# A two-layer decoder: the context similarity inside the second attention's pipeline, and its common row in bf16 parts

**Profile.** The page is one execution under the profiler, slowest core; times in us unless marked ns, Lnnn a source line. Parts: engine busy times, 40 slices in busy tenths (PEclk is TensorE's granted clock), DMA queues, the critical chain, the costliest instruction groups (busy, mean ns, idle before and its releaser), DMA issues. The chain is left out here.

```text
span 1131.0 us, 24967 instructions; the slowest of 8 cores (1124.1 to 1131.0 us)
## 1 busy us (share of the span) xinstructions
PE 986.8 (87%) x9652; PEld 663.5 (59%) x9722; DVE 767.3 (68%) x1553; ACT 648.2 (57%) x1422; POOL 363.0 (32%) x637
## 2 busy tenths in 40 slices
PE   3999976899989848988869999999999688799996
PEld 1454434566656514444447778777777455467885
DVE  4435425589999646889737888898888645476653
ACT  3234227777666638988947666666564144227763
POOL 2433422113334126788721031212122235332000
PEclk9999997899999989989989999999999869889999
DMA  8400800000000050000020000100000051003551
GB/s 261 154 2 30 268 0 2 1 2 1 1 2 2 2 196 1 1 1 1 1 81 2 2 2 3 39 3 2 3 2 2 23 190 38 1 2 130 187 164 43
DMA packets 13454, 52.24 MB, mean 46 GB/s; under 512 B 2635, under 2 KB 2891, under 8 KB 10008
## 3 DMA queue, kind: packets, MB, share of 16 engines
q1 hardware_dynamic: 12904, 47.49, 12.6%
q10 hardware_dynamic: 432, 3.15, 0.9%
HBM read 49.58 MB, written 1.05 MB: 45 GB/s over the span
## 5 line engine op out<-in xcount | busy, mean ns | idle before, releaser
L643 ACT ACTIVATE x_probs<-x_banks,x_ntop 128x77 f32<-128x77 f32 x256 | 79.1, 334 | 22.2 <-DVE x_ntop L525 22.2
L1300 POOL TENSOR_TENSOR a_rs<-a_mv,all_eps 128x1 f32<-128x1 f32 x16 | 3.0, 190 | 197.7 <-DVE a_mv L1349 197.7
L1115 PE MATMUL f_banks<-store_store,f_qhT 128*128 128x512 bf16 x248 | 59.0, 388 | 2.7 <-DVE all_x L1026 1.5
L1105 PE MATMUL f_banks<-store_first,f_qxT 128*128 128x512 bf16 x125 | 40.8, 409 | 22.6 <-ACT f_qxT L1041 22.5
L2084 DVE TENSOR_TENSOR store_store<-store_store 128x1024 bf16<-128x1024 f32 x30 | 37.2, 1241 | 28.0 <-ACT store_store L2134 27.9
L643 ACT ACTIVATION_READ_ACCUMULATOR x_probs<-x_banks,x_ntop 128x1 f32 x256 | 55.1, 215 | 0.0
L990 DVE SCALAR_TENSOR_TENSOR f_hid<-f_banks,store_scale,f_b 128x512 f32<-128x512 f32 x64 | 45.4, 745 | 13.3 <-DMA f_b<-in_b_f 8.3
L1637 PE MATMUL a_banks<-a_xh,store_wh 128*128 128x128 bf16 x512 | 50.5, 222 | 3.2 <-ACT a_v L1529 1.8
L2389 PE MATMUL l_banks<-all_x,store_store 128*128 128x256 bf16 x384 | 48.4, 277 | 4.2 <-DVE all_x L2112 3.2
L1637 PE MATMUL a_banks<-a_xl,store_wh 128*128 128x128 bf16 x512 | 50.4, 222 | 0.0
L1637 PE MATMUL a_banks<-a_xh,store_wl 128*128 128x128 bf16 x512 | 50.3, 222 | 0.0
(11 more groups left out here) (380 smaller groups left out, 2979.2 us busy)
## 6 DMA issues: line engine op xcount, KB each, us to landing
store_store<-in_w_f SPq DMA_DIRECT2D x32, 512.0 KB, 4.2
store_store<-in_w_f SPq DMA_DIRECT2D x8, 1024.0 KB, 17.0
all_x<-in_x SPq DMA_DIRECT2D x16, 256.0 KB, 3.4
store_store<-in_w_x SPq DMA_DIRECT2D x4, 1024.0 KB, 7.9
store_store<-in_w_a ACTq DMA_DIRECT2D x3, 1024.0 KB, 12.3
store_store<-in_w_x0q SPq DMA_DIRECT2D x1, 1024.0 KB, 7.9
store_store<-in_w_x0k SPq DMA_DIRECT2D x1, 1024.0 KB, 10.4
store_store<-in_w_x0v SPq DMA_DIRECT2D x1, 1024.0 KB, 13.0
```

The source lines that it names most:

```text
L643: e = nc.scalar.activation(probs[:, p, h], psS(j)[:, n], ACT.Exp, bias=ntop[:, p, h:h + 1], accum_out=total[:, p, h:h + 1])
L1105: mm = nc.tensor.matmul(psH(n), qxT[:, p, c, :], ffn.up(c)[:, n * D:(n + 1) * D], start=c == 0, stop=c == DC - 1)
L1115: mm = nc.tensor.matmul(psY, qhT[:, p, c, :], ffn.down(c), start=c == 0, stop=c == FC - 1)
```

**Starting point.**

| | us |
|---|---|
| median of 3 runs | 1132.49 |
| the profiled execution's own time | 1132.79 |
| its span, slowest core (1124.1 to 1131.0) | 1131.0 |
| PE busy | 986.8 (87%) |
| DVE busy | 767.3 (68%) |
| ACT busy | 648.2 (57%) |
| POOL busy | 363.0 (32%) |

**Computes.**

```python
x = x + _L1_attn_ref(_layernorm(x), ...)        # segments of 64 tokens, memory carried along
x = x + _L1_xattn_ref(_layernorm(x), ctx, w_sim, b_sim, W_qv, b_qv)

# _L1_xattn_ref(encoder_hc, decoder_hq, ...), with d = 512 and 77 context rows
w1, w2, w3 = w_sim[:d], w_sim[d:2*d], w_sim[2*d:]
Sim = (hc @ w1)[:, :, None] + (hq @ w2)[:, None, :] + einsum('bid,bjd->bij', hc * w3, hq) + b_sim[0]
A = softmax(Sim, axis=2)
hq_hat = einsum('bij,bjd->bid', A, hq)
Batt = softmax(max(Sim, axis=2), axis=1)        # over all 2048 tokens of the batch
hc_hat = einsum('bi,bid->bd', Batt, hc)         # one row for all tokens
feats = concatenate([hc, hq_hat, hc * hq_hat, hc * hc_hat], -1)
hcq = feats @ W_qv + b_qv
```

**Modification.** In the attention's pipeline every tile of `x`, once its residual is added, gets its statistics (DVE), its scale (POOL), its normalisation in place (ACT), its turn (PE), its two bf16 parts (ACT, DVE), its similarity (PE) and its maximum (DVE), at lags 6 and 7; the pipeline has 23 passes then. The context stage keeps the 4 own tiles alone, its order is written out by hand, and the maxima are there from the start. The common row is split into three bf16 parts, which stand in rows 0, 32 and 64 of `parts` and are added by one bf16 product with `first_rows`, whose rows 0, 32 and 64 are ones and whose others are zero. The products for the common row and for the inner bias move into the attention's pipeline too.

```diff
+            def new_scale(t, p):            # GpSimd: four small operations
+                reached(pool, new_mv_ready, t)
...
-            run_stages(pool, [(0, layernorm_scale), (4, once(low_context)), (6, each(low_w2)),
-                              (6, choose)])
+            run_stages(pool, [(6, choose), (6, new_scale), (0, layernorm_scale), (4, once(low_context)),
+                              (6, each(low_w2))])
...
+            def new_statistics(t, p):
+                reached(dve, x_added, t)
+                nc.vector.bn_stats(new_stats[:, p, :], x[:, t]).then_inc(new_stats_done, 1)
...
+                nc.vector.bn_aggr(new_mv[:, p, :], new_stats[:, p, :]).then_inc(new_mv_ready, 1)
+            def low_new(t, p):
+                reached(dve, new_high, t)
+                freed(dve, sim_psum, t)
...
+            def sim_tops(t, p):
+                reached(dve, sim_psum, t)
+                nc.vector.tensor_reduce(late.ntop[:, t:t + 1], psSim, AX_X, ALU.max, negate=True).then_inc(sim_top, 1)
...
-            run_stages(dve, [(4, shift), (3, read_memory(0)), (5, low_a), (3, remember(0)), (2, sigma_q),
+            run_stages(dve, [(4, shift), (3, read_memory(0)), (5, low_a), (6, finish(choose_last)), (6, new_statistics),
+                             (3, remember(0)), (7, sim_tops), (2, sigma_q),
                              (1, low_xn), (0, statistics), (4, combine), (3, read_memory(1)), (2, sigma_k),
-                             (5, residual), (3, remember(1)), (1, once(context_weights)),
-                             (10, each(low_inner)), (6, finish(choose_last))])
+                             (6, low_new), (5, residual), (3, remember(1)), (1, once(context_weights)),
+                             (3, once(common_row)), (5, once(inner_bias)), (10, each(low_inner))])
...
+            def new_normalise(t, p):
+                reached(act, new_rs_ready, t, 4, 4)
+                reached(act, chosen, t)
+                nc.scalar.activation(x[:, t], x[:, t], ACT.Identity, scale=new_rs[:, p, 1:2],
+                                     bias=new_rs[:, p, 3:4]).then_inc(new_ready, 1)
...
-                             (2, keep_k), (2, keep_v), (0, normalise), (3, once(high_context)), (5, each(high_w2)),
+                             (6, new_normalise), (2, keep_k), (6, high_new), (2, keep_v), (0, normalise), ...
...
+            def similarity(t, p):
+                reached(pe, new_low, t)
...
+                nc.tensor.matmul(psSim, late.first_rows[:], late.parts[:], start=True, stop=False)
+                for n, (s, w) in enumerate([(new_h, late.gh), (new_l, late.gh), (new_h, late.gl)]):
+                    for c in range(DC):
+                        mm = nc.tensor.matmul(psSim, s[:, p, c], w[:, c], start=False, stop=n == 2 and c == DC - 1)
...
-            run_stages(pe, [(3, turn_sk), (3, read_memory(0)), (5, turn_a), (2, queries), (4, turn_probs), (3, sum_update(0)),
-                            (1, turn_xn), (2, keys), (4, attend), (3, read_memory(1)), (2, values),
-                            (5, out_projection), (3, sum_update(1)), (3, local_scores)])
+            run_stages(pe, [(2, once(common_row)), (4, once(inner_bias)),
+                            (3, turn_sk), (3, read_memory(0)), (5, turn_a), (2, queries), (4, turn_probs), (3, sum_update(0)),
+                            (1, turn_xn), (2, keys), (7, similarity), (4, attend), (3, read_memory(1)), (2, values),
+                            (6, turn_new), (5, out_projection), (3, sum_update(1)), (3, local_scores)])
```

In the context stage, TensorE's order:

```diff
-            run_stages(pe, [(2, turn_xn), (4, similarity), (7, finish(weighted_sums)), (8, finish(mean)),
-                            (0, begin(common_row)), (2, spread(0, DC, context_w1)), (6, spread(0, DC, inner_bias)),
-                            (6, spaced(turn_probs)), (7, spaced(context_means)), (8, spaced(project_context))], N)
+            for c in range(DC):
+                context_w1(c)
+            turn_xn(0, 0)
+            turn_xn(1, 1)
+            weighted_sums()
+            similarity(0, 0)
+            turn_xn(2, 0)
+            similarity(1, 1)
+            turn_xn(3, 1)
+            turn_probs(0, 0)
+            mean()
+            similarity(2, 0)
+            turn_probs(1, 1)
+            context_means(0, 0)
+            similarity(3, 1)
+            turn_probs(2, 0)
+            project_context(0, 0)
...
+            context_means(3, 1)
+            project_context(3, 1)
             run_stages(pe, [(0, project), (2, turn_xs), (3, inner)], OWN)
```

More of the change, by code:

```diff
@@ L1204, in l1_attention @@
         minus_one = ph.sb("minus_one", [P, 1])
+        new_stats = ph.sb("new_stats", [P, 2, 6])
+        new_mv = ph.sb("new_mv", [P, 2, 2])
+        new_rs = ph.sb("new_rs", [P, 2, 4])
+        new_h, new_l = (inf.store[:, u * F + 2 * D + P:u * F + 3 * D + P].bitcast(BF16)
+                        .rearrange("p (b c t) -> p b c t", b=2, c=DC) for u in (3, 5))
         mask = ph.sb("mask", [P, SEG], BF16)
@@ L1237, in l1_attention @@
          chosen) = (ph.sem(n) for n in names)
+        names = ("new_stats_done new_mv_ready new_rs_ready new_ready newT_psum new_high new_low sim_psum "
+                 "sim_top").split()
+        (new_stats_done, new_mv_ready, new_rs_ready, new_ready, newT_psum, new_high, new_low, sim_psum,
+         sim_top) = (ph.sem(n) for n in names)
         block = ctx.enter_context(nc.Block())
@@ L1300, in layernorm_scale @@
                     nc.gpsimd.tensor_tensor(to, a, b, op).then_inc(rs_ready, 1)
+            def new_scale(t, p):
+                reached(pool, new_mv_ready, t)
+                freed(pool, new_ready, t)
+                steps = [(new_rs[:, p, 0:1], new_mv[:, p, 1:2], eps[:], ALU.add),
+                         (new_rs[:, p, 1:2], new_rs[:, p, 0:1], minus_half[:, 0:1], ALU.pow),
+                         (new_rs[:, p, 2:3], new_mv[:, p, 0:1], new_rs[:, p, 1:2], ALU.mult),
+                         (new_rs[:, p, 3:4], new_rs[:, p, 2:3], minus_one[:], ALU.mult)]
+                for n, (to, a, b, op) in enumerate(steps):
+                    if n:
+                        reached(pool, new_rs_ready, t, n, 4)
+                    nc.gpsimd.tensor_tensor(to, a, b, op).then_inc(new_rs_ready, 1)
             def choose(t, p):
@@ L1334, in context_weights, with common_row @@
                                             late.wsim[:, 0, c:c + 1], ALU.mult, ALU.add).then_inc(late.g_ready, 1)
+            def common_row():
+                crow, parts = late.crow, late.parts
+                middle, last = slice(32, 64), slice(64, 96)
+                nc.vector.memset(late.first_rows[:], 0.0).then_inc(late.rows_zero, 1)
+                dve.wait_ge(late.rows_zero, 1)
+                for n in range(3):
+                    nc.vector.memset(late.first_rows[32 * n:32 * n + 1], 1.0).then_inc(late.rows_made, 1)
+                dve.wait_ge(late.crow_psum, 1)
+                nc.vector.tensor_scalar(crow[:], psRow, late.bsim[:], None, ALU.add).then_inc(late.crow_ready, 1)
+                dve.wait_ge(late.crow_ready, 1)
+                nc.vector.tensor_copy(parts[:], crow[0:96]).then_inc(late.crow_part, 1)
+                dve.wait_ge(late.crow_part, 1)
+                nc.vector.tensor_tensor(crow[middle], crow[middle], parts[middle], ALU.subtract).then_inc(late.crow_part, 1)
+                nc.vector.tensor_tensor(crow[last], crow[last], parts[last], ALU.subtract).then_inc(late.crow_part, 1)
+                dve.wait_ge(late.crow_part, 3)
+                nc.vector.tensor_copy(parts[middle], crow[middle]).then_inc(late.crow_part, 1)
+                nc.vector.tensor_copy(parts[last], crow[last]).then_inc(late.crow_part, 1)
+                dve.wait_ge(late.crow_part, 5)
+                nc.vector.tensor_tensor(crow[last], crow[last], parts[last], ALU.subtract).then_inc(late.crow_part, 1)
+                dve.wait_ge(late.crow_part, 6)
+                nc.vector.tensor_copy(parts[last], crow[last]).then_inc(late.crow_part, 1)
@@ L1449, in choose_last @@
                 nc.vector.scalar_tensor_tensor(out=own[:, k], in0=x[:, TB - 1], scalar=mine[:, PARTS - 1:PARTS],
-                                               in1=own[:, k], op0=ALU.mult, op1=ALU.add)
+                                               in1=own[:, k], op0=ALU.mult, op1=ALU.add).then_inc(chosen, 1)
             def residual(t, p):
@@ L1592, in turn_sk, with turn_new, common_row, inner_bias @@
                 mm.then_inc(skT_psum, 1)
+            def turn_new(t, p):
+                reached(pe, new_ready, t)
+                if t == 0:
+                    pe.wait_ge(late.bias_ready, 1)
+                freed(pe, sim_top, t, back=1)
+                for c in range(DC):
+                    mm = nc.tensor.transpose(psNew[:, c * P:(c + 1) * P], x[:, t, c * P:(c + 1) * P], ident[:])
+                mm.then_inc(newT_psum, 1)
+            def similarity(t, p):
+                reached(pe, new_low, t)
+                if t == 0:
```

(167 more changed lines are left out.)

60 lines of the change are left out of this document (33 added, 27 removed).

**After the run.** New time over old: 1.0199, so slower.

The changed kernel took 1155.38 us (median of 4 runs, 1153.96 to 1156.23) against 1132.6 before: ratio 1.0199, 95% interval 1.0181 to 1.0216. It is slower by 22.8 us, where 20 us less were forecast. The profiled execution has a span of 1153.2 us.

A forecast was written before the change was run, and what follows sets the result against it. TensorE was taken to set the pace in the attention loop, narrowly ahead of VectorE, and in the context stage. From 1132.5 us, 45 saved in the stage and 25 added gave about 1112 us, range 1102 to 1123.

The forecast's parts named there:

- 42 us of TensorE and 4 us of waits: Context stage: removing sixteen tiles' work and the lone weights chain behind the last tile saves 46 us in all, taken as 45.
- Ten full passes at 1.2 us make 12: Attention loop: the added turn and similarity lengthen each full pass by 1.2 us on a full TensorE, 12 us over ten.
- 0.44 us for the turn and 0.6 for the similarity: Attention loop, per tile: TensorE time added for the turn and for the similarity with its common row.
- VectorE's new operations: Attention loop: they add about 1.9 us a pass, bringing VectorE from 12.3 to 14.2 us.
- the narrow lead of TensorE: Attention loop: with VectorE at 14.2 us in a pass grown to 15.0, TensorE still sets the pace.
- The drain: End of the attention loop, where VectorE and TensorE wait for one another: about 5 us more.
- The piece behind the last residual: After the loop: the last tile's statistics, scale, turn, split and maximum take 5 to 6 us.
- Common row and inner bias: Their products, moved ahead out of the context stage, add 2 to 3 us.
- The bf16 common row: In place of an fp32 row, worth tenths of a microsecond per tile, already in the sums.
- The strongest way to the other side: VectorE makes sixteen passes 3 us longer each, low-clock dependent stage takes 70 us: about 1167 us; chance of slower 0.04.

**Why the prediction was wrong.**

The forecast was 1112 us, by 45 us saved in the context stage and 25 us added ahead of it. The kernel took 1155.4. Before and after differ so: start of the loop +13.6 us, loop +25.1, behind its last residual +7.2, context stage -21.2, what follows -3.6, what comes ahead +1.1; together +22.2 in the profiles' spans.

The main cause is in the context stage; ahead of it the moved work cost nearly as much more than forecast. The stage became 21 us shorter, from 91.3 to 70.1 us, and not 45, because GpSimd's configuration was changed four times on the stage's critical chain: once for each of the two reductions over the partitions and once on the way back from each, with 9.3, 9.6, 5.8 and 7.4 us of idle GpSimd. With the two reductions left out and a plain copy in the place of each, the changed kernel took 1125.5 us, 29.8 us less, and was faster than the kernel before at 1132.6; its stage took 41.4 us. The same edit on the kernel before saved 2.8 us, since there the first change ran in 8.7 us in which GpSimd had nothing to do, and both reductions followed it. Putting the own tiles' scales first and the reductions side by side, two changes instead of four, gave back 15.7 us (1139.7).

Point by point:

- "42 us of TensorE and 4 us of waits" for the remaining stage. This step failed by the most. The TensorE part was fair: TensorE was busy for 38.6 of the stage's 70.1 us. The waits were 4 us by the estimate and 31.5 in the run; without the reductions the stage took 41.4 us, 35.3 of them busy, so 6.1 us of waits. The forecast had no term for the two reductions: I had read them as 0.38 and 0.39 us, and passed over the 6.93 us of "issue" behind them. Before, they stood behind 8.7 us in which GpSimd was idle anyway, and the change took that shelter away.
- "Ten full passes at 1.2 us make 12", on TensorE, with VectorE close behind it. The pass was misread, 13.9 us where it is 18.5, from two rows that share a helper's line. The extra per pass came out all the same: the first eleven gaps between residuals grew by 13.6 us, 1.2 each. That is partly luck, since the terms named for it, 0.44 us for the turn and 0.6 for the similarity, make 1.04. VectorE's new operations took 1.93 us a pass, as forecast (1.9), but its busy time from the first to the sixth residual rose only from 16.3 to 17.1 us a pass: one old addition of 128x512 that took 1.13 us on average there took 0.69 in the changed kernel, for a reason that isn't settled. At 87 of 100 us in these passes, against 88 before, VectorE was no nearer to the limit, so the narrow lead of TensorE came from the misread pass.
- The drain, forecast at 5 us more, took 11.5: the last gap between residuals alone grew from 4.6 to 11.8 us, because the turn of the last tile but one stands ahead of the last output projection in TensorE's order and waits 5.1 us for its statistics, scale and normalisation, and the projection behind it took 4.9 us at a granted clock of 0.56, where it had taken 2.8 at 1.00. The piece behind the last residual, forecast at 5 to 6, took 7.2. With the similarity of the sixteen tiles left out, loop and tail returned to 255.7 and 2.7 us and the kernel took 1125.6 us, so that work costs about 30 us.
- Common row and inner bias, "2 to 3" us, cost 13.6 at the loop's start. The pipeline isn't full there, and TensorE takes what stands first. With the common row's product, for whose factors it waited 3.7 us, it was 4.2 us later; then it waited 1.2 us for the row and worked 6.2 us on the inner bias's 32 one-column products, and the granted clock was 0.61 from 615 to 621 us, while they ran, and 0.50, the lower of its two levels (1.2 GHz), over the 5 us behind them. With the inner bias alone put back into the stage the start was 5.2 us shorter, though the kernel only 2.9 (1152.5).
- The bf16 common row was priced at tenths of a microsecond per tile, which was the right order: with the fp32 product put back the loop was 5.7 us longer, 0.4 us a pass, and the kernel 6.9 (1162.3).
- The strongest way to the other side named a short stage of 70 us, held by low clock and dependent steps, and a loop slowed by VectorE. A stage of 70 us is what came, but by another way: 28.7 us of it went with the two reductions. VectorE didn't slow the loop.

The terms ahead of the stage (start, passes, drain and tail) alone missed by 21 us (46 against 25), as much as the whole forecast gain: without the two reductions the kernel ended at 1125.5 us, still above the range's upper end of 1123.

**What to carry to other kernels.**

Two operations of 0.4 us each cost 29.8 us here, through the changes of configuration ahead of them and behind them, and 2.8 us where idle time hid the first change: look for such changes and for "issue" time, also ahead of the first plain operation behind them, and keep such operations side by side, behind idle time. When a stage is shortened, list what ran in its slack, since that is now on the path. And work moved into a full pipeline has four prices, those of the full passes, the start, the drain and the tail; here the full passes were 13.6 of 46 us.

**What the runs showed of the hardware.**

- The idle time of GpSimd behind a change of its configuration was 5.6 to 15.3 us over all cores of the changed kernel and its variants with four changes, and 5.7 to 12.3 on their slowest cores. On the changed kernel's slowest core the first two took 9.3 and 9.6 us while weight transfers ran (291 and 319 GB/s), and the later two 5.8 and 7.4 with hardly a transfer (3 GB/s or less). But the transfers don't explain it alone: on core 7 of the same execution the first took 6.2 us at 270 GB/s and the third 10.0 us at 2 GB/s. What sets the length isn't settled.
- The granted clock fell from 1.00 to the lower level while TensorE worked without a gap on 32 one-column fp32 products, behind a wait of 1.15 us: 1.00 over the 15 us ahead, 0.61 from 615 to 621 us (5.65 us busy), 0.50 over the next 5 us. Without these products, in the run with the inner bias put back, it fell for a shorter time, behind waits of 2.29 and 0.53 us: 0.50 from 622 to 624 us and 1.00 again from 626. So the fall isn't shown to be due to the one-column products alone.
- A one-row fp32 product of 77 columns cost 0.34 us more of TensorE's time at full clock than a 96-row bf16 product of the same columns (0.92 against 0.58 us from the row's start to the next stage).
